# The leftover tiles of the gated MLP on the two column halves of the array, in one PSUM bank, with a new turn order

## The chip, the cores and the metric

The kernel runs on one core of one Trainium2 chip. The metric is the time of one execution on the device in microseconds (us), the median of several runs. Five engines work side by side and are held in step by semaphores: TensorE (PE) for matmuls, VectorE (DVE), ScalarE (ACT), GpSimd (POOL), and SyncE (SP), which issues DMAs.

## What is computed

The input X holds 4 sequences of 1024 tokens of 256 numbers, in float32. Two blocks follow one another, each on a residual path with layer norms around it:

```
x = x + layernorm(attn(layernorm(x)))     # 16 heads of 16: gated linear attention, running sums along the sequence
x = x + layernorm(ffn(layernorm(x)))      # two layers:

def _layer(x, ...):
    h = shift_token(x)                    # half of the columns come from the token before
    q, k, v = split(h @ wqkv)             # 8 heads of 64
    ... l2norm, rotary, local attention over windows of 128 and the one before
    x = x + o @ wo
    h = layernorm(shift_token(x)) * lg + lb
    h = h @ w1 + b1                       # 256 -> 2 x 682
    a, g = split(h)
    x = x + (a * gelu(g)) @ w2 + b2       # 682 -> 256
```

HID = 682 is what matters here: five tiles of 128 columns and a leftover of 42, for the value a and for the gate g.

## The kernel before

The four sequences are four units, each cut into 8 chunks of 128 tokens. Each unit has its own tiles and its own PSUM tile of two banks (`psum0` to `psum3`, 1024 columns; BANK = 512 is where the second begins). A chunk passes through a fixed list of steps: the linear attention (xT, qT, kT, tok, s1a, s1b, cum, gcT, o1, shift, tok2, s2a, s2b, o2, cproj), then for each of two layers h (transpose), v, qk, rotary, qkT (transposes), sA and sB (scores), p0 to p3 (transposes of the softmax), rdT, av, wo, xs, h2T, and the MLP: w1g and w1a for tiles 0 to 3, w1g2 and w1a2 for tiles 4 and 5, and w2.

The units are threads A, B, C and D, that is `psum0` to `psum3`. No scheduler runs on the chip: for each engine a string in PERIOD says whose turn it is, letter by letter, and BEGIN says where in its list of steps each thread stands when a round begins (the second number is by how many chunks it is ahead). `walk` writes the first and last rounds out and puts the rounds between them into a loop. Within its string an engine takes the steps strictly in order; a step that waits holds up all those behind it.

In the MLP each matmul has the weights as its stationary tile (128 rows by 128 or, for tile 5, 42 columns) and the tokens, `hT`, as the moving one. The gate's results go to the first bank and the value's to the second. ACT adds the gate's bias and takes the gelu into `big` (gelu, gelu2); DVE then adds the value's bias and multiplies (L1191, hid, hid2). w1g2 waits for gelu, w1a2 for hid, and w2 for hid2. P is 128, HALF is 64, HLAST is 42, HT is 6 and KD, the number of contraction halves, is 2.

Of the kernel before, what the change touches and what calls it, by code (L numbers as in the profile page):

```python
# [6 lines left out]
ALU = mybir.AluOpType  # L7
# [3 lines left out]
P = 128  # L11
D = 256
KD = D // P
# [7 lines left out]
HALF = P // 2  # L21
# [7 lines left out]
HID = 682  # L29
HT = (HID + P - 1) // P  # L30
HLAST = HID - (HT - 1) * P
# [14 lines left out]
def layered(names):  # L46
# [28 lines left out]

THREADS = {"A": 0, "B": 1, "C": 2, "D": 3}
PERIOD = {
    "sp": "BACBCCCDABDABCDDCDADBAABA",
    "pool": "BDBCBBACACABDDDDCCCDBBBBCAAACDCBBBAAAACBBAACCDACCCCDACBDADBBBAADADCACDBBDDCCCDDDACBADBBAADDD"
          "AA",  # L80
    "act": "CAAAAACDBABBBBBCABCCBADDBDBCACCCCBCACACBCBABAACBDCADDDDBDAAAAADDBAACBBBCABCDDCABDDCCDADBCCCA"
          "ACBADBDCDDBDDDBBCDACBCDDBADAACABABDBBCACADDBDDBDADACBABBDCCCCCDD",
    "pe": "DCACDDAACCADBCBCDBACBDCBCDCCABCDABDDBCBCCBBACBABAACABABCACABBBAAADCCBCDBCADCADBADDCADACAADDC"
          "AADBBACDACCADBBAADDCBDCDABDBDCADBDBACCABCCAADBDBCBCDBCBDDCBDDBCDDACADBDCCDBACDDDCADBCDABCAAB"
          "CBBDAADADABDBDABABCABACBABBDCBACCDBD",
    "dve": "BABADDCCBBBDAABCADCAACDBCBBABBADDBCDBCDDADBCCCBCCBCADBBACCBCBCCAAABCACBBABCBAABABCAACADDDDBB"
          "BBBAAACACCADDBBDDAACAADCDDBAACACBDCACCCDAABDDABBCCCCCDDCCBDABCBBACADCDDCCDDABDDBACADDBCAADCC"
          "DDBBBDBBADADDCBCBADACDBBDDADDDDAABBCABCCADDACABDDDBCBBACDDCBADBCCAADADAC",
}
BEGIN = {  # L90
# [5 lines left out]
}  # L96


# [14 lines left out]
def build(nc, x, table, q1T, k1T, k2T, gw, sw, cT, wqkv, qs, ks, wo, lg, lb, w1, b1, w2, b2, out):  # L113
    with ExitStack() as ctx:
# [17 lines left out]
        w1_s = [sb(f"w1_{l}", KD, 2 * HID) for l in range(DEPTH)]  # L132
# [3 lines left out]
        b1a, b1g = ([sb(f"{n}_{l}", HT) for l in range(DEPTH)] for n in ("b1a", "b1g"))  # L136
# [12 lines left out]
        big = per_unit("big", 2048)  # L149
        K, V = per_unit("K", 3, AT, P), per_unit("V", 3, INNER)  # L150
        qT = per_unit("qT", KD * 2 * (P + 1))
        hT = per_unit("hT", KD, P + 1)
# [40 lines left out]
        BANK = 512  # L193
# [460 lines left out]
        def _(pe):  # L654
# [36 lines left out]
            def stage(s, l, u):  # L691
                S = psum[u]
# [145 lines left out]
                elif s in ("p0", "p1", "p2", "p3"):  # L838

                    i = int(s[1])  # L840
                    pe.wait_ge(act_done[u], at(act_done, u, f"e{i}_{l}"))
                    if i < 2:
                        pe.wait_ge(dve_done[u], at(dve_done, u, f"m3_{l}"))
                    else:
                        out_of_bank = act_done if i == 2 else dve_done
                        pe.wait_ge(out_of_bank[u], at(out_of_bank, u, f"p{i - 2}_{l}"))
                    keys = seen(u, l, prog.first[u])[1]
                    for h in range(2):
                        for n in range(keys.start, keys.stop):
                            c0 = (i % 2) * BANK + (2 * h + n) * P  # L850
                            p0 = 512 * i + (2 * h + n) * P
                            ins = tr(S[:, c0:c0 + P], big[u][:, p0:p0 + P], ident[:, :])  # L852
                    ins.then_inc(*I(u, f"{s}_{l}"))
                    yield
                elif s == "rdT":
                    pe.wait_ge(dve_done[u], at(dve_done, u, f"p3_{l}"))
                    pe.wait_ge(pool_done[u], at(pool_done, u, f"rdb_{l}"))
                    for t in range(AT):
                        ins = tr(S[:, BANK + t * P:BANK + (t + 1) * P], rdb[u][:, t * P:(t + 1) * P], ident[:, :])
                    ins.then_inc(*I(u, f"rdT_{l}"))  # L860
                    yield
                elif s == "av":
                    pe.wait_ge(act_done[u], at(act_done, u, f"p2_{l}"))
                    slots, keys = seen(u, l, prog.first[u])
                    for t in range(AT):
                        for n in range(keys.start, keys.stop):
                            for r in range(2):
                                h = 2 * t + r
                                ins = mm(S[r * AD:(r + 1) * AD, t * P:(t + 1) * P],  # L869
                                         V[u][:, WINDOW[l].start + n, h * AD:(h + 1) * AD],  # L870
                                         big[u][:, 256 * h + n * P:256 * h + (n + 1) * P],
                                         start=n == keys.start, stop=n == keys.stop - 1)
                    ins.then_inc(*I(u, f"av_{l}"))
                    yield
                elif s == "wo":
                    pe.wait_ge(dve_done[u], at(dve_done, u, f"oT_{l}"))
                    for t in range(AT):
                        ins = mm(S[:, BANK:BANK + D], oT[u][:, t, :], wo_s[l][:, t, :], start=t == 0, stop=t == AT - 1)  # L878
                    ins.then_inc(*I(u, f"wo_{l}"))
                    yield  # L880
                elif s == "xs":

                    pe.wait_ge(dve_done[u], at(dve_done, u, f"x_{l}"))
                    if again(u):
                        pe.wait_ge(row_kept[l][u], prog.chunk[u] * 16)
                    ins = mm(S[:, 0:P], shift[:, :], X[u][:, P:D], start=True, stop=prog.first[u],
                             skip_group_check=True)
                    if again(u):
                        rows = slice(QUAD * u, QUAD * u + 1)
                        ins = mm(S[0:QUAD, 0:P], ident[rows, QUAD * u:QUAD * (u + 1)], row127[l][rows, :],  # L890
                                 start=False, stop=True, skip_group_check=True)
                    ins.then_inc(*I(u, f"xs_{l}"))
                    yield
                elif s == "h2T":
                    pe.wait_ge(dve_done[u], at(dve_done, u, f"hn_{l}"))
                    for k in range(KD):
                        ins = tr(S[:, k * P:(k + 1) * P], hn[u][:, k * P:(k + 1) * P], ident[:, :])
                    ins.then_inc(*I(u, f"h2T_{l}"))
                    yield
                elif s in ("w1g", "w1a", "w1g2", "w1a2"):  # L900

                    if s == "w1g":
                        pe.wait_ge(act_done[u], at(act_done, u, f"h2T_{l}"))
                    elif s == "w1g2":
                        pe.wait_ge(act_done[u], at(act_done, u, f"gelu_{l}"))
                    elif s == "w1a2":
                        pe.wait_ge(dve_done[u], at(dve_done, u, f"hid_{l}"))
                    c, o = (0, HID) if s[2] == "g" else (BANK, 0)
                    for n, j in enumerate(HID_TILES[s[3:]]):
                        m = P if j < HT - 1 else HLAST  # L910
                        for k in range(KD):
                            ins = mm(S[0:m, c + n * P:c + (n + 1) * P], w1_s[l][:, k, o + j * P:o + j * P + m],  # L912
                                     hT[u][:, k, 1:P + 1], start=k == 0, stop=k == KD - 1)
                    ins.then_inc(*I(u, f"{s}_{l}"))
                    yield
                elif s == "w2":
                    pe.wait_ge(dve_done[u], at(dve_done, u, f"hid2_{l}"))
                    for j in range(HT):
                        m = P if j < HT - 1 else HLAST
                        ins = mm(S[:, 0:D], big[u][0:m, 768 + j * P:768 + (j + 1) * P], w2_s[l][0:m, j, :],  # L920
                                 start=j == 0, stop=j == HT - 1)
                    ins.then_inc(*I(u, f"w2_{l}"))
                    yield
# [5 lines left out]
        def _(dve):  # L929
# [49 lines left out]
            def stage(s, l, u):  # L979
# [203 lines left out]
                elif s in ("w1a", "w1a2"):  # L1183
# [4 lines left out]
                    dve.wait_ge(act_done[u], at(act_done, u, f"gelu{n}_{l}"))  # L1188
                    for i, j in enumerate(HID_TILES[n]):
                        m = P if j < HT - 1 else HLAST  # L1190
                        ins = v.scalar_tensor_tensor(big[u][0:m, 768 + j * P:768 + (j + 1) * P],  # L1191
                                                     S[0:m, BANK + i * P:BANK + (i + 1) * P], b1a[l][0:m, j:j + 1],
                                                     big[u][0:m, j * P:(j + 1) * P], ALU.add, ALU.mult)
                    ins.then_inc(*I(u, f"hid{n}_{l}"))
                    yield
                elif s == "w2":
# [60 lines left out]
```

## Time and profile before

| | |
|---|---|
| median of 3 runs | 2199.42 us (2198.47 to 2205.74) |
| the profiled execution | 2201.61 us, span from first to last instruction 2199.0 us |
| PE busy | 2055.4 us, 93% of the span |
| DVE busy | 1612.4 us, 73% |
| ACT / POOL busy | 1034.8 us / 643.7 us |
| mean granted clock of PE | 0.975 of 2.4 GHz |

A matmul in float32 stands in the trace as two records, a transpose as one. A record's duration holds the way through the array; records overlap, and the distance between two starts tells what one costs. In a form such as 128*42 128x128 the first pair is the stationary tile (rows * columns), the second the result's or the moving tile's size. A row of the timeline gives start and length in us, engine, line, what is written and read, the form, how many records, and in brackets the idle time of the engine ahead of it and what ended it. A row of the stretches gives the limits, the length, the busy time and count of PE, PE's weight loads, DVE, ACT and POOL, then PE's mean granted clock, the DMA share and GB/s.

### The profile page before, as it was taken

To read this page: it belongs to the slowest core of one execution; us is meant where nothing else is said; L and a number is where in the kernel's file an instruction comes from. 1 tells how busy PE (TensorE), PEld (TensorE's weight loads), DVE (VectorE), ACT (ScalarE), POOL (GpSimd) and SP (SyncE) were. 2 spreads that over 40 slices of the span, in tenths; PEclk is the share of its full clock that TensorE was granted. 3 is DMA by queue.
4 is the path that set the end of the run, shared out by engine and by line. 5 is a ranking of instruction groups with operands and counts; after the bars stand their busy time and mean duration, and the time that the engine had idled before them with its cause. 6 is when DMAs were issued, how large, how long until landed. Compare 5 with 4: busy or idle time off the path is not lost.

```text
span 2199.0 us, 44222 instructions
## 1 busy us (share of the span) xinstructions
PE 2055.4 (93%) x14704; PEld 1493.3 (68%) x14704; DVE 1612.4 (73%) x4864; ACT 1034.8 (47%) x2546; POOL 643.7 (29%) x898
## 2 busy tenths in 40 slices
PE   5889998999989999899998999989999999999997
PEld 3467765777657776577766777667776677756776
DVE  5776689567885668856698567985679866888653
ACT  2255634555345643456434564255542556435552
POOL 3333233223332223322233313333123322333221
PEclk8899999999999999999999999999999999999998
DMA  6000010001000010000100001000010000100000
GB/s 204 1 20 32 27 33 1 30 23 37 23 11 20 25 36 23 16 15 25 36 23 20 11 25 47 12 20 11 25 50 9 20 20 26 41 6 20 20 33 17
DMA packets 46593, 60.27 MB, mean 27 GB/s; under 512 B 11964, under 2 KB 28944, under 8 KB 46352
## 3 DMA queue, kind: packets, MB, share of 16 engines
q1 hardware_dynamic: 41744, 53.03, 7.1%
q10 hardware_dynamic: 4608, 4.20, 0.6%
q8 instruction: 130, 2.13, 0.4%
q14 instruction: 111, 0.91, 0.1%
HBM read 19.43 MB, written 4.19 MB: 11 GB/s over the span
## 4 chain that ended last, share of the span: by engine, by line
PE 63%; issue 17%; DVE 13%; POOL 3%; ACT 3%; DMA 0%; POOLq 0%; DVEq 0%; ACTq 0%
PE psum L912 9%; PE psum L811 8%; PE psum L920 5%; PE psum L801 5%; PE psum L878 5%; PE psum L869 4%; PE psum L852 4%; PE psum L665 3%; PE psum L834 3%; PE psum L679 2%; PE psum L818 2%; ACT big L526 2%; PE psum L785 2%; PE psum L714 2%; PE psum L687 1%
## 5 line engine op out<-in xcount | busy, mean ns | idle before, releaser
L912 PE MATMUL psum<-hT,w 128*128 128x128 f32 (+1 forms) x3072 | 399.8, 280 | 1.3 <-ACT hT L526 1.1
L912 PEld LDWEIGHTS psum<-hT,w 128*128 128x128 f32 (+1 forms) x3072 | 351.9, 180 | 46.4 <-issue 26.5
L403 POOL TENSOR_TENSOR rstd<-ve,mhalf 128x1 f32<-128x1 f32 x192 | 112.6, 588 | 774.0 <-DVE ve L951 441.4
L526 ACT ACTIVATE big<-big,gr 128x256 f32<-128x256 f32 (+1 forms) x512 | 293.6, 577 | 18.6 <-DVE gr L1139 14.3
L495 POOL TENSOR_TENSOR zz<-zz,mhalf 128x16 f32<-128x16 f32 x64 | 186.2, 2909 | 207.4 <-DVE zz L1093 207.4
L811 PE MATMUL psum<-wqkv,hT 128*128 128x512 f32 x512 | 236.4, 603 | 1.8 <-ACT V L526 1.8
L526 ACT ACTIVATE big<-psum 128x1024 f32<-128x1024 f32 (+2 forms) x192 | 135.1, 713 | 137.0 <-PE psum L811 81.1
L526 ACT ACTIVATE hT<-psum 128x256 f32<-128x256 f32 x128 | 48.7, 381 | 314.3 <-PE psum L792 284.1
L1133 DVE CUSTOM_DVE_ANT_0 big<-psum,band 128x256 f32<-128x256 f32 (+1 forms) x512 | 187.0, 403 | 11.1 <-issue 11.1
L920 PE MATMUL psum<-w,big 128*128 128x256 f32 (+1 forms) x768 | 193.4, 393 | 0.7 <-DVE big L1191 0.7
L526 ACT ACT_TABLE_LOAD x146 | 187.3, 1283 | 13.9 <-PE psum L696 11.3
L526 ACT ACTIVATE big<-psum,b1g 128x128 f32<-128x128 f32 (+1 forms) x384 | 112.4, 367 | 161.5 <-PE psum L912 160.4
L1191 DVE SCALAR_TENSOR_TENSOR big<-psum,b1a,big 128x128 f32<-128x128 f32 (+1 forms) x384 | 109.5, 343 | 104.4 <-PE psum L912 103.1
L811 PEld LDWEIGHTS psum<-wqkv,hT 128*128 128x128 f32 x512 | 97.5, 195 | 122.5 <-issue 114.3
L526 ACT ACTIVATE qT<-psum 128x512 f32<-128x512 f32 (+1 forms) x160 | 89.3, 558 | 170.5 <-PE psum L818 74.7
L920 PEld LDWEIGHTS psum<-w,big 128*128 128x128 f32 (+1 forms) x768 | 135.3, 189 | 47.6 <-issue 33.3
L959 DVE TENSOR_TENSOR big<-psum,tri 128x1024 f32<-128x1024 f32 x128 | 154.5, 1212 | 6.3 <-PE psum L665 5.8
L665 PE MATMUL psum<-big,V 64*128 64x512 f32 x512 | 142.1, 639 | 16.9 <-DVE VE L1055 11.5
L801 PE MATMUL psum<-wqkv,hT 128*128 128x512 f32 x256 | 137.3, 662 | 8.5 <-ACT hT L526 8.5
L852 PE MATMUL psum<-ident,big 128*128 128x128 f32 x960 | 134.7, 280 | 9.0 <-DVE gr L1133 6.8
L834 PE MATMUL psum<-K,qT 64*128 64x256 f32 (+1 forms) x1024 | 135.9, 390 | 7.1 <-DVE gr L1133 3.7
L852 PEld LDWEIGHTS psum<-ident,big 128*128 128x128 f32 x960 | 109.3, 143 | 48.0 <-issue 21.5
(144 smaller groups left out, 3704.9 us busy)
## 6 DMA issues: line engine op xcount, KB each, us to landing
K<-K SPq DMA_DIRECT2D x64, 256.0 KB, 2.3
V<-V SPq DMA_DIRECT2D x64, 256.0 KB, 2.5
K<-x SPq DMA_DIRECT2D x32, 128.0 KB, 2.4
x<-x SPq DMA_DIRECT2D x32, 128.0 KB, 2.2
out<-V ACTq DMA_DIRECT2D x32, 128.0 KB, 1.7
wqkv<-wqkv SPq DMA_DIRECT2D x2, 1536.0 KB
w<-w SPq DMA_DIRECT2D x2, 1364.0 KB
w<-w SPq DMA_DIRECT2D x2, 640.0 KB
```

The costliest lines, as they stand in the source:

```text
L403: g.tensor_tensor(rstd[u][:, :], ve[u][:, :], mhalf[:, 0:1], ALU.pow).then_inc(*I(u, name))
L495: g.tensor_tensor(rnorm[u][:, :], ssq[u][:, :], mhalf[:, :], ALU.pow).then_inc(*I(u, f"rnorm_{l}"))
L526: return nc.scalar.activation(out_, in_, func, **kw)
L665: ins = mm(psum[u][:, r * BANK:(r + 1) * BANK], k_rows[u][rows, t, :], sc[u][rows, BANK * t:BANK * (t + 1)], start=True, stop=True)
L801: ins = mm(S[:, 0:INNER], hT[u][:, k, 1 - k:1 - k + P], wqkv_s[l][:, k, 2 * INNER:3 * INNER], start=k == 0, stop=k == KD - 1)
L811: ins = mm(S[:, n * BANK:(n + 1) * BANK], hT[u][:, k, 1 - k:1 - k + P], wqkv_s[l][:, k, n * INNER:(n + 1) * INNER], start=k == 0, stop=k = ...
L834: ins = mm(S[:, c0 + P * keys.start:c0 + P * keys.stop], qrT[u][rows, i, :], K[u][rows, slots, i, :], start=True, stop=True)
L852: ins = tr(S[:, c0:c0 + P], big[u][:, p0:p0 + P], ident[:, :])
L912: ins = mm(S[0:m, c + n * P:c + (n + 1) * P], w1_s[l][:, k, o + j * P:o + j * P + m], hT[u][:, k, 1:P + 1], start=k == 0, stop=k == KD - 1)
L920: ins = mm(S[:, 0:D], big[u][0:m, 768 + j * P:768 + (j + 1) * P], w2_s[l][0:m, j, :], start=j == 0, stop=j == HT - 1)
L959: v.tensor_tensor(kept_scores(u, half).rearrange("p (h n) -> p h n", h=LPT), psum[u][:, :].rearrange("p (h n) -> p h n", h=LPT), tri[:, No ...
L1133: ins = v.tensor_tensor_reduce(big[u][:, 256 * h + P * keys.start:256 * h + P * keys.stop], S[:, c0 + P * keys.start:c0 + P * keys.stop], ...
```

## The change

Tile 5 of the gate and tile 5 of the value, 42 columns each, are both computed in w1g2 now. Their results stand in the first bank at columns 128 to 255: the gate's in partitions 0 to 41, as before, and the value's in partitions 64 to 105, so the two use the two column halves of the array, turn by turn. w1a2 keeps the value's tile 4 alone. DVE reads the value's leftover from its new place. All strings of PERIOD and BEGIN are new too; of these a line stands here, the rest below by its effect.

```diff
 PERIOD = {
...
-    "pe": "DCACDDAACCADBCBCDBACBDCBCDCCABCDABDDBCBCCBBACBABAACABABCACABBBAAADCCBCDBCADCADBADDCADACAADDC"
...
+    "pe": "CBADABDABACBCDBABDBDDCDCADABCBBCBAACABADACDABDBADDCACCBBADABBDACDBDCAADBDCADBAADACCBCCADCCAA"
...
 BEGIN = {
...
-    "pe": {"A": (0, 1), "B": (0, 1), "C": (43, 0), "D": (8, 1)},
...
+    "pe": {"A": (0, 1), "B": (48, 0), "C": (6, 1), "D": (47, 0)},
...
@@ -907,10 +907,17 @@
                         pe.wait_ge(dve_done[u], at(dve_done, u, f"hid_{l}"))
                     c, o = (0, HID) if s[2] == "g" else (BANK, 0)
                     for n, j in enumerate(HID_TILES[s[3:]]):
-                        m = P if j < HT - 1 else HLAST
+                        if j == HT - 1:
+                            continue
                         for k in range(KD):
-                            ins = mm(S[0:m, c + n * P:c + (n + 1) * P], w1_s[l][:, k, o + j * P:o + j * P + m],
+                            ins = mm(S[:, c + n * P:c + (n + 1) * P], w1_s[l][:, k, o + j * P:o + (j + 1) * P],
                                      hT[u][:, k, 1:P + 1], start=k == 0, stop=k == KD - 1)
+                    if s == "w1g2":
+
+                        for k in range(KD):
+                            for p0, o in ((0, HID), (HALF, 0)):
+                                ins = mm(S[p0:p0 + HLAST, P:2 * P], w1_s[l][:, k, o + HID - HLAST:o + HID],
+                                         hT[u][:, k, 1:P + 1], start=k == 0, stop=k == KD - 1, skip_group_check=True)
                     ins.then_inc(*I(u, f"{s}_{l}"))
                     yield
                 elif s == "w2":
@@ -1188,9 +1195,10 @@
                     dve.wait_ge(act_done[u], at(act_done, u, f"gelu{n}_{l}"))
                     for i, j in enumerate(HID_TILES[n]):
                         m = P if j < HT - 1 else HLAST
-                        ins = v.scalar_tensor_tensor(big[u][0:m, 768 + j * P:768 + (j + 1) * P],
-                                                     S[0:m, BANK + i * P:BANK + (i + 1) * P], b1a[l][0:m, j:j + 1],
-                                                     big[u][0:m, j * P:(j + 1) * P], ALU.add, ALU.mult)
+                        a = S[0:m, BANK + i * P:BANK + (i + 1) * P] if j < HT - 1 else S[HALF:HALF + m, P:2 * P]
+                        ins = v.scalar_tensor_tensor(big[u][0:m, 768 + j * P:768 + (j + 1) * P], a,
+                                                     b1a[l][0:m, j:j + 1], big[u][0:m, j * P:(j + 1) * P],
+                                                     ALU.add, ALU.mult)
                     ins.then_inc(*I(u, f"hid{n}_{l}"))
                     yield
                 elif s == "w2":
```

The rows below are PE's instructions in the order of the program, with the buffers' numbers: `psum2` or `hT2` is unit 2's. A count is of matmuls here. Lines after the MLP's matmuls have moved: L912 before is L913 after, the leftover's is L919, and w2's L920 is L927.

First place: the program's end on PE. Before, the last rows are unit 2's alone, from rdT (L859) to w2:

```order
L859 MATMUL psum2<-ident,qT2 128x128 x4
L869 MATMUL psum2<-big2,V2 64x128 x16
L878 MATMUL psum2<-wo_1,big2 128x256 x4
L886 MATMUL psum2<-X2,shift 128x128
L890 MATMUL psum2<-row127_1,ident 32x128
L897 MATMUL psum2<-ident,hn2 128x128 x2
L912 MATMUL psum2<-hT2,w1_1 128x128 x18
L912 MATMUL psum2<-hT2,w1_1 42x128 x2
L912 MATMUL psum2<-hT2,w1_1 128x128 x2
L912 MATMUL psum2<-hT2,w1_1 42x128 x2
L920 MATMUL psum2<-w2_1,big2 128x256 x6
```

In the changed kernel the last rows are those of units 1 and 3; the twelve from xs of unit 3 (L890) on:

```order
L890 MATMUL psum3<-row127_1,ident 32x128
L913 MATMUL psum1<-hT1,w1_1 128x128 x16
L897 MATMUL psum3<-ident,hn3 128x128 x2
L913 MATMUL psum1<-hT1,w1_1 128x128 x2
L919 MATMUL psum1<-hT1,w1_1 42x128 x4
L913 MATMUL psum1<-hT1,w1_1 128x128 x2
L913 MATMUL psum3<-hT3,w1_1 128x128 x8
L927 MATMUL psum1<-w2_1,big1 128x256 x6
L913 MATMUL psum3<-hT3,w1_1 128x128 x10
L919 MATMUL psum3<-hT3,w1_1 42x128 x4
L913 MATMUL psum3<-hT3,w1_1 128x128 x2
L927 MATMUL psum3<-w2_1,big3 128x256 x6
```

The two leftover rows of 2 matmuls in a pass have become one of 4, ahead of the value's tile 4, and two units take turns up to the last one's MLP.

Second place: the linear attention's end, in the last round ahead of the loop, where h (L792), v (L801) and qk (L811) of the first layer begin. Before, from unit 0's cproj (L785) on:

```order
L785 MATMUL psum0<-cw,hn0 128x256 x2
L792 MATMUL psum1<-ident,X1 128x128 x2
L801 MATMUL psum1<-wqkv_0,hT1 128x512 x2
L811 MATMUL psum1<-wqkv_0,hT1 128x512 x4
L792 MATMUL psum0<-ident,X0 128x128 x2
L801 MATMUL psum0<-wqkv_0,hT0 128x512 x2
L811 MATMUL psum0<-wqkv_0,hT0 128x512 x4
L818 MATMUL psum3<-ident,big3 128x128 x8
```

In the changed kernel, from unit 2's h on:

```order
L792 MATMUL psum2<-ident,X2 128x128 x2
L785 MATMUL psum0<-cw,hn0 128x256 x2
L801 MATMUL psum2<-wqkv_0,hT2 128x512 x2
L811 MATMUL psum2<-wqkv_0,hT2 128x512 x4
L751 MATMUL psum1<-ident,hn1 128x128 x2
L673 MATMUL psum1<-qT1,S11 128x128 x2
L679 MATMUL psum1<-big1,VE1 32x128 x16
L687 MATMUL psum1<-VE1,K1 128x128 x2
L792 MATMUL psum0<-ident,X0 128x128 x2
L665 MATMUL psum3<-big3,V3 128x512 x2
L801 MATMUL psum0<-wqkv_0,hT0 128x512 x2
```

Unit 1's and unit 0's h, v and qk stood in one block; now another unit's steps stand between each unit's h and v.

Third place, same round: unit 0's transposes of q and k (L818) and its first scores (L834). Before:

```order
L834 MATMUL psum1<-K1,qT1 128x256 x4
L725 MATMUL psum2<-ident,V2 128x128 x2
L818 MATMUL psum0<-ident,big0 128x128 x8
L834 MATMUL psum3<-K3,qT3 128x256 x4
L665 MATMUL psum2<-big2,V2 128x512 x2
L834 MATMUL psum0<-K0,qT0 128x256 x4
```

In the changed kernel:

```order
L834 MATMUL psum2<-K2,qT2 128x256 x4
L818 MATMUL psum0<-ident,big0 128x128 x8
L834 MATMUL psum0<-K0,qT0 128x256 x4
L763 MATMUL psum3<-ident,hT3 128x128 x2
L665 MATMUL psum1<-big1,V1 128x512 x2
L725 MATMUL psum3<-ident,V3 128x128 x2
```

Two steps of other units stood between unit 0's transposes and its first scores; now none does.

## Rows read from the trace of the kernel before

**Rows 1.** The page: busy share of PE; the span in 40 slices.

```profile
PE 2055.4 (93%) x14704; PEld 1493.3 (68%) x14704; DVE 1612.4 (73%) x4864; ACT 1034.8 (47%) x2546; POOL 643.7 (29%) x898
...
PE   5889998999989999899998999989999999999997
...
PEclk8899999999999999999999999999999999999998
```

**Rows 2.** Stretches of a round, and the last 35 us.

```profile
1085.00:1105.00 20.00, 16.83 (x142) 13.84 (x140) 13.38 (x34) 4.68 (x12) 6.91 (x12) 0.83 0.22 70
1145.00:1165.00 20.00, 17.18 (x125) 9.38 (x125) 18.72 (x48) 4.36 (x7) 9.26 (x16) 1.00 0.00 1
1165.00:1185.00 20.00, 17.65 (x116) 11.64 (x116) 19.39 (x48) 7.62 (x15) 9.98 (x6) 0.91 0.01 2
1245.00:1285.00 40.00, 39.98 (x273) 29.45 (x271) 28.11 (x70) 25.00 (x56) 13.17 (x13) 1.00 0.07 27
2164.00:2199.00 35.00, 21.53 (x119) 16.90 (x118) 9.93 (x31) 5.04 (x11) 3.41 (x5) 0.77 0.08 27
```

**Rows 3.** Groups by line and form: busy us, mean ns of one | idle before.

```profile
L912 PE MATMUL psum<-hT,w 128*128 128x128 f32 x2560 | 329.7, 280 | 1.3 <-ACT hT L526 1.1 <-DVE big L1191 0.2
...
L869 PE MATMUL psum<-big,V 128*64 128x128 f32 x1920 | 122.3, 277 | 0.0
...
L912 PE MATMUL psum<-hT,w 128*42 128x128 f32 x512 | 81.2, 280 | 0.0
...
L526 ACT ACTIVATE qT<-psum 128x512 f32<-128x512 f32 x128 | 76.9, 601 | 108.8 <-PE psum L818 74.7 <-PE psum L859 34.1
```

**Rows 4.** Timeline of PE, in the MLP stretch of a round.

```profile
1331.39 1.95 PE L912 MATMUL psum<-hT,w 128*128 128x128 f32 x16
1333.18 0.39 PE L886 MATMUL psum<-X,shift 128*128 128x128 f32 x2
1333.49 0.40 PE L890 MATMUL psum<-row,ident 1*32 1x128 f32 x2
...
1336.54 0.38 PE L897 MATMUL psum<-ident,hn 128*128 128x128 f32 x2
1336.76 1.17 PE L912 MATMUL psum<-hT,w 128*128 128x128 f32 x8
...
1345.88 1.03 PE L834 MATMUL psum<-K,qT 64*128 64x256 f32 x8
1346.84 1.28 PE L912 MATMUL psum<-hT,w 128*128 128x128 f32 x8
1348.04 3.05 PE L920 MATMUL psum<-w,big 128*128 128x256 f32 x12
1351.03 1.09 PE L852 MATMUL psum<-ident,big 128*128 128x128 f32 x8
```

**Rows 5.** Timeline of PE, around the loop's turn and behind it.

```profile
1358.79 0.71 PE L673 MATMUL psum<-qT,S 128*128 128x128 f32 x4 [3.07 <-issue]
...
1369.94 1.97 PE L869 MATMUL psum<-big,V 128*64 128x128 f32 x32
1371.84 0.44 PE L725 MATMUL psum<-ident,V 128*128 128x128 f32 x2
```

**Rows 6.** Timeline of PE, the last 100 us.

```profile
2117.62 2.95 PE L920 MATMUL psum<-w,big 128*128 128x256 f32 x12
2120.50 1.09 PE L852 MATMUL psum<-ident,big 128*128 128x128 f32 x8
...
2167.46 0.63 PE L859 MATMUL psum<-ident,qT 128*128 128x128 f32 x4 [2.28 <-POOL qT L500]
...
2190.28 3.05 PE L920 MATMUL psum<-w,big 128*128 128x256 f32 x12 [0.69 <-DVE big L1191]
```

**Rows 7.** Waits of PE: us in total, times, longest.

```profile
PE psum L792 <- DVE X L956: 12.9, 9, 2.1
...
PE psum L801 <- ACT hT L526: 8.5, 16, 0.6
```

More of the change, by code:

```diff
@@ L77 @@
 PERIOD = {
[L78 to L82, printed above, removed]
-    "pe": "DCACDDAACCADBCBCDBACBDCBCDCCABCDABDDBCBCCBBACBABAACABABCACABBBAAADCCBCDBCADCADBADDCADACAADDC"
[L84 to L88, printed above, removed]
+    "sp": "DDDBDABCAACCDCBBDACAACBBA",
+    "pool": "CBBCDACBBBDDABBDADBAACCCCDDAABAAABDCCADADDBCBABBDDDCBDAACCBADAACCBADCBCDABBBCBCDCDCDAACDBADA"
+          "AC",
+    "act": "ACBAAACABADBDDCBABADBBBBABADDDBDBDCCDBCADABDACDACCADAAAACCCCACABBDBCDADCCABACDCBBBBCBDDADDDB"
+          "AABCCADCCCCDACAACAABBCBBADCBABCDDBBDCBCDDCABCBBCADACDBDDCDDBDCDA",
+    "pe": "CBADABDABACBCDBABDBDDCDCADABCBBCBAACABADACDABDBADDCACCBBADABBDACDBDCAADBDCADBAADACCBCCADCCAA"
+          "DBCABCDABCDACDCABCCACABCDCADBCDBABDABDBAABCDBCBADCBADCCDCCADCCAABCBCDBBCABACBCBADBBCADCDDCDB"
+          "ABDBDACDDACCBBAADCADCBBADADDBBDDCBDD",
+    "dve": "BADBBCDDCAAAAADBBAACCBBDBBDBCABDDACDDDABBCBBADABCACBABCABDCBCDCAABDADADADADCBDBCDCBCDCAAAADA"
+          "DBCCAADBAADCCBBACDCCABABDBDCBDADDADCCACABBBBBCDDCDDDCABBADDBBDDABCDBCCCBCAAABAACCBDDCCBACADC"
+          "CAABDCCCCBABDAABDCBABBCBBDCDCCCCBBDACBBAADDDDCDCCABDDABDBDCCACCDABDDAAAC",
 }
 BEGIN = {
[5 rows of a table removed]
[5 rows of a table added]
 }
```

8 rows, old and new, of the table BEGIN are left out of this document.

## Prediction

> **What bounds the kernel now.** I read the page's busy shares first, then its slices, then stretches of one round of the loop. TensorE (PE) is busy 2055.4 of 2199 us, and the slices show it at nine tenths nearly everywhere but at the very start and end [rows 1]. A round has two kinds of stretch [rows 2]. In the MLP and softmax stretch PE is busy 39.98 of 40 us while VectorE (DVE) has 28.11: there PE alone sets the pace, and PE time taken out is time won. In the linear attention stretch DVE has 18.72 and 19.39 of 20 us and PE 17.18 and 17.65: there PE waits for DVE, and a shorter PE step wins nothing. All that the edit removes (w1g2 and w1a2 are MLP steps) lies in the first kind. At the loop's turn PE stands 3.07 us for "issue" [rows 5], and the window around an earlier turn has PE at 16.83 of 20 with a granted clock of 0.83 [rows 2]; that turn stays, so it costs nothing new.
>
> **The leftover tiles.** There are 4 units x 8 chunks x 2 layers = 64 passes through the MLP. A matmul of this kernel is two records in the trace; before, each pass has one leftover tile in w1g2 and one in w1a2, four records each: 512 records of 128x42, as long as a full 128x128 record would be (280 ns from start to end) [rows 3]. What counts is the time from one start to the next. Sixteen full records of w1g take from 1331.39 to 1333.18, 1.79 us, so 0.112 us each; a step of four full and four leftover records takes from 1346.84 to 1348.04, 1.20 us, though eight records would be 0.90 [rows 4]. The 0.30 is the array changing shape. It can be taken apart: two full records ahead of a step of 32 columns take 0.31 (1333.18 to 1333.49), two ahead of a full step 0.22 (1336.54 to 1336.76), so leaving a shape costs 0.09 [rows 4]; a w2 step behind a leftover takes 2.99 us (1348.04 to 1351.03) [rows 4], one behind a full-array step 2.88 (2117.62 to 2120.50) [rows 6], so entering one costs 0.11.
>
> *w1a2.* Its leftover goes away. Of the 1.20 us remain four full records, 0.45, and 0.10 for entering from the row-halves of the scores ahead of it: 0.65 saved, and 0.11 at the step behind, together 0.76 us a pass. 64 x 0.76 = 48.6 us would be the whole gain if every such visit stood between full-array steps.
>
> *w1g2.* Four leftover records become eight, in four pairs on the two column halves. The nearest row is av, which alternates between the same halves, in one bank too: 32 records from 1369.94 to 1371.84 are 1.90 us, 0.059 each [rows 5], against 0.112 alone. Eight are 0.47, what four alone take (0.45). I cost this at nothing; if the pairs do not overlap it is 4 x 0.112 x 64 = 28.7 us (a rival below). The Trainium skill (TensorE: Matmul & The Clock Gate, Part 3: Packing small matmuls, "The mechanism") says that a weight load overlaps a matmul in flight only where the row group differs; two column halves share all rows, and by that rule the pairs would go one behind the other and this step would cost those 28.7 us. Row L869 does not agree, as 0.059 us a record leaves no room for it.
>
> *DVE.* The leftover's multiply reads partitions 64 to 105 of the other bank: same shape, same count. It waits for the same two steps as before. Nothing.
>
> **The order.** Visits do not all stand between full-array steps, and the new order moves neighbours, so I counted the changes of shape over PE's whole order: 1043 before; 946 if only the edit were made; 985 in the changed kernel. So 58 go, and 39 that the edit alone would have saved come back. The sum by streaming and shape: 64 x 4 x 0.112 = 28.7 us, and 58 x 0.09 (leaving alone) = 5.2 to 58 x 0.20 = 11.6: 34 to 40 us. I take **38**, since the steps entered are mostly plain matmuls, which pay both ends.
>
> *Waits.* PE waited 12.9 us for DVE X at L792 (h) and 8.5 us for ACT hT at L801 (v) [rows 7]. The second piece of order above shows why: unit 1's h, v and qk stood directly behind one another, then unit 0's. Now unit 2's v has unit 0's cproj ahead of it and unit 0's v a pair of scores, and h stands further from its own cproj: up to 21 us could go. Against that, the third piece: unit 0's first scores now stand directly behind its own transposes, and ScalarE must copy two tiles of 128x512 between them, 601 ns each [rows 3]: 1.2 us x 8 chunks, some 10 us. And part of what is won ahead of a DVE that is full (19.39 of 20) only moves to the next wait. Net from -10 to +16 (2 us a round, if that stretch loses as much as a third of its present PE idle time of 2.82 + 2.35 us again); I take **-4**.
>
> *The end.* In the last 35 us PE is busy 21.53 at a mean clock of 0.77 [rows 2]: unit 2 is alone from 2167.46 on, each step waiting for the one before, until PE ends at 2193.33 [rows 6]. Of the 13.5 us idle, 5.7 lie behind the last matmul (final norm and store) and stay; 7.8 are waits between steps. The first piece of order shows units 1 and 3 alternating there now, so each covers the other until the last MLP; with the clock at its upper level in part of it. Between 0 and 11 us; I take **-5**.
>
> **The sum.** The profiled execution took 2201.6 us (span 2199.0). 2201.6 - 38 - 4 - 5 = 2154.6. It lies 2.2 above the median of the three runs, 2199.42, so against that median: **2152 us**, 2.1% less.
>
> **Rivals.** First, the new order's waits eat the gain: the time ends between 2193 and 2206 (0.3% either way, about what a measurement of this kernel can tell from no change). For it: PE's margin in the linear attention stretch hangs on DVE, and the steps there are ordered anew. Against: it takes 41 to 54 us, 5 to 7 us in each of 8 rounds, as much as PE's whole idle time in those two windows again. A milder form gives back 20 to 40 us: 2172 to 2193.
>
> Second, the edit doesn't do what it says: pairs on the two halves go one behind the other, streaming saves nothing, and only the changes of shape and the end are won: 2152 + 28.7 = 2181. L869 at 0.059 us speaks against it plainly.
>
> Third, on the other side: DVE becomes the bound. Its place is the stretch from the first masked scores to the last cproj; units 0 and 2 now pass it first, units 1 and 3 behind them, and every microsecond by which DVE's queue falls further behind there is one of PE. It has 1.9 us left of 40 in the two windows [rows 2]. It decides from 6.7 us more per round: 8 x 6.7 = 54 us, to 2206 and over; 8 us a round gives 2216. Against: the DVE work there is the same, and the steps of units 1 and 3 that now lie between (out-projection and MLP of the chunk before) load PE far more than DVE.
>
> Fourth, better than forecast: the same mixing takes 2 to 3 us a round from the waits in that stretch, beside the -4: 2125 to 2135.
>
> **How the numbers follow.** The forecast within 2135 to 2172 gets 0.61; better than 2135, 0.11; given back in part or halves that do not overlap, 2172 to 2193, 0.13 (0.03 of it the halves); no difference 0.07; slower 0.08. Faster is the sum of the first three, 0.85. The range 2125 to 2188 leaves out the 0.15 at and above no difference, a bit of the partial case and little below.
>
> **What the profile would show.** Leftover records of L919 still 512, in pairs a few ns apart; w1a2 of four records taking 0.45 to 0.55 us; a w1g2 of twelve records as long as before, some 1.2 us. PE busy lower by about 40 us with the MLP stretch still full. L801's waits near nothing, a new one of about 1 us for L834 behind ACT K in each round. Fewer than 10 us between the waits of the last 35 us, with two units in them. I am wrong if w1g2 grows by 0.4 us, if PE's idle time in the linear attention stretch rises by over 5 us a round, or if the loop's turn, now between other steps, stands longer than its 3 us.

## The result and the profile after

The changed kernel takes **2104.27 us** (median of 4 runs, 2103.07 to 2108.37) against 2201.38 us in the same session: a ratio of 0.9561, 95% interval 0.9538 to 0.9583, 97 us less. The forecast was 2152, with a range from 2125 to 2188. The direction was right; the size was not: the gain is twice the one forecast.

The page of the profiled execution (2105.0 us, span 2103.1), with the lines that answer to [rows 1], and its mean clock:

```profile
PE 1983.0 (94%) x14704; PEld 1448.1 (69%) x14704; DVE 1612.1 (77%) x4864; ACT 1028.9 (49%) x2535; POOL 637.1 (30%) x898
...
PE   5899999999999999999999999999999999999998
...
PEclk8999999999999999999999999999999999999999
```

```profile
core 0: 2103.1 us, clock 0.989
```

PE is busy for 72.4 us less (2055.4 to 1983.0) and idle for 23.5 us less (143.6 to 120.1); together that is the 95.9 us by which the span shrank. DVE does the same work (1612.4 and 1612.1). The mean granted clock rose from 0.975 to 0.989. In the traces the clock stands at one of two levels, 1.2 or 2.4 GHz, so a mean c over a span T means 2 x (1 - c) x T at the lower one: 110 us before, 46 us after, to some 2 us as the mean is rounded.

The MLP in a round, timeline of PE, against [rows 4]:

```profile
1051.34 0.61 PE L913 MATMUL psum<-hT,w 128*128 128x128 f32 x4
1051.88 0.64 PE L919 MATMUL psum<-hT,w 128*42 128x128 f32 x8
1052.46 1.13 PE L665 MATMUL psum<-big,V 64*128 64x512 f32 x4
...
1061.16 0.64 PE L919 MATMUL psum<-hT,w 128*42 128x128 f32 x8
1061.73 0.44 PE L763 MATMUL psum<-ident,hT 128*128 128x128 f32 x2
1062.09 0.71 PE L913 MATMUL psum<-hT,w 128*128 128x128 f32 x4
1062.63 0.38 PE L725 MATMUL psum<-ident,V 128*128 128x128 f32 x2
```

The merged leftovers take 0.58 us (1051.88 to 1052.46) and 0.57 (1061.16 to 1061.73) for eight records, and a w1a2 behind a full-array step 0.54 (1062.09 to 1062.63). Both are as forecast. The two records of a pair start 7 ns apart (1051.884 and 1051.891).

The largest waits of PE after, against [rows 7] (total us, times, longest):

```profile
PE psum L818 <- DVE big L1124: 23.6, 18, 1.6
PE psum L744 <- issue: 12.7, 5, 3.2
PE psum L859 <- POOL qT L500: 12.2, 9, 1.5
...
PE psum L834 <- ACT K L526: 10.3, 10, 1.3
```

L792 and L801 have left this list, and L834 behind ScalarE's copy has grown from 3.3 us to 10.3, 1.0 us a time, as forecast; the turn of the loop (issue) is nearly the same. Not forecast are L818 and L859, 36 us together, where before they had 9.5. Nor is it forecast that three other waits would go or shrink; before, they were:

```profile
PE psum L665 <- DVE VE L1055: 11.5, 11, 1.4
PE psum L751 <- POOL hn L440: 9.0, 9, 1.6
PE psum L785 <- DVE V L966: 7.8, 15, 2.0
```

After, L665 no longer waits for this step and L785 not at all, and L751 has 1.3 us left.

The two programs in four parts each, cut where PE's rounds begin (limits, length, busy time and count of PE, PEld, DVE, ACT, POOL, then PE's clock); first before, then after:

```profile
0.00:278.90 278.90, 237.67 (x1603) 167.50 (x1603) 191.47 (x602) 122.18 (x320) 86.14 (x159) 0.95 0.17 56
278.90:1901.90 1623.00, 1546.69 (x11162) 1127.76 (x11162) 1218.15 (x3648) 780.98 (x1908) 477.78 (x637) 0.98 0.07 23
1901.90:2164.10 262.20, 249.59 (x1824) 181.17 (x1823) 192.85 (x585) 126.58 (x308) 76.37 (x99) 0.99 0.06 22
2164.10:2199.00 34.90, 21.43 (x119) 16.88 (x118) 9.93 (x31) 5.04 (x11) 3.41 (x5) 0.76 0.08 27
```

```profile
0.00:258.20 258.20, 222.64 (x1556) 158.04 (x1556) 188.13 (x589) 116.13 (x308) 85.07 (x157) 0.96 0.19 61
258.20:1821.30 1563.10, 1496.92 (x11181) 1095.52 (x11181) 1219.32 (x3650) 779.68 (x1902) 471.69 (x636) 0.99 0.07 24
1821.30:2075.10 253.80, 242.33 (x1830) 177.66 (x1828) 193.00 (x585) 126.62 (x308) 76.70 (x99) 1.00 0.07 23
2075.10:2103.10 28.00, 21.07 (x142) 16.86 (x140) 11.63 (x42) 6.42 (x17) 3.62 (x6) 0.94 0.08 29
```

The six full rounds give 59.9 of the 95.9 us, the start 20.7, the stretch behind the rounds 8.4 and the very end 6.9. PE's idle time, length less busy time, falls by 10.1, 5.7, 1.1 and 6.5 us. The parts do not hold quite the same work, as the units stand further apart or closer at each cut.

### The profile page after: what moved, and what is told of

Read it like the earlier page. It is cut to its first block, busy times and chain, and to the rows that moved or that the text cites. A ratio compares the mean times of both kernels' runs of the same rounds, so it can differ in the third digit from the quotient of the medians.

```text
span 2103.1 us, 44216 instructions
## 1 busy us (share of the span) xinstructions
PE 1983.0 (94%) x14704; PEld 1448.1 (69%) x14704; DVE 1612.1 (77%) x4864; ACT 1028.9 (49%) x2535; POOL 637.1 (30%) x898
## 4 chain that ended last, share of the span: by engine, by line
PE 42%; issue 31%; DVE 16%; POOL 8%; ACT 2%; DMA 0%; POOLq 0%; DVEq 0%; SPq 0%; ACTq 0%
PE psum L913 6%; PE psum L869 5%; PE psum L927 4%; PE psum L811 4%; PE psum L878 4%; PE psum L852 3%; PE psum L834 3%; PE psum L801 2%; DVE big L966 2%; ACT big L526 2%; PE psum L665 2%; DVE zz L1097 1%; DVE big L1113 1%; PE psum L859 1%; POOL rstd L403 1%
## 5 line engine op out<-in xcount | busy, mean ns | idle before, releaser
L913 PEld LDWEIGHTS psum<-hT,w 128*128 128x128 f32 x2560 | 302.4, 191 | 36.6 <-issue 31.7
L913 PE MATMUL psum<-hT,w 128*128 128x128 f32 x2560 | 323.8, 278 | 1.1 <-ACT hT L526 0.9
L811 PE MATMUL psum<-wqkv,hT 128*128 128x512 f32 x512 | 232.4, 596 | 0.0
L1199 DVE SCALAR_TENSOR_TENSOR big<-psum,b1a,big 128x128 f32<-128x128 f32 (+1 forms) x384 | 116.2, 344 | 117.1 <-ACT big L526 89.6
L927 PE MATMUL psum<-w,big 128*128 128x256 f32 (+1 forms) x768 | 192.9, 393 | 1.0 <-DVE big L1199 1.0
L811 PEld LDWEIGHTS psum<-wqkv,hT 128*128 128x128 f32 x512 | 94.7, 190 | 111.0 <-issue 107.8
L927 PEld LDWEIGHTS psum<-w,big 128*128 128x128 f32 (+1 forms) x768 | 135.3, 189 | 48.7 <-issue 25.1
L500 POOL TENSOR_TENSOR qT<-gr,ones 128x512 f32<-128x512 f32 x64 | 70.9, 1107 | 321.0 <-DVE gr L1160 321.0
L665 PE MATMUL psum<-big,V 64*128 64x512 f32 x512 | 145.8, 651 | 18.7 <-DVE big L966 9.2
L834 PE MATMUL psum<-K,qT 64*128 64x256 f32 (+1 forms) x1024 | 138.6, 388 | 13.1 <-ACT K L526 10.3
L1097 DVE TENSOR_REDUCE zz<-big 128x16 f32<-128x1024 f32 x64 | 77.5, 1212 | 68.7 <-ACT big L526 68.7
```

Of the source, the lines that this page charges most:

```text
L665: ins = mm(psum[u][:, r * BANK:(r + 1) * BANK], k_rows[u][rows, t, :], sc[u][rows, BANK * t:BANK * (t + 1)], start=True, stop=True)
L811: ins = mm(S[:, n * BANK:(n + 1) * BANK], hT[u][:, k, 1 - k:1 - k + P], wqkv_s[l][:, k, n * INNER:(n + 1) * INNER], start=k == 0, stop=k = ...
L834: ins = mm(S[:, c0 + P * keys.start:c0 + P * keys.stop], qrT[u][rows, i, :], K[u][rows, slots, i, :], start=True, stop=True)
L913: ins = mm(S[:, c + n * P:c + (n + 1) * P], w1_s[l][:, k, o + j * P:o + (j + 1) * P], hT[u][:, k, 1:P + 1], start=k == 0, stop=k == KD - 1)
```

## The experiments

Each ratio is against runs of the kernel before in the same session on the same chip; diffs are excerpts, and "..." stands for code left out.

**The edit in the old order.** The MLP of the changed kernel under PERIOD and BEGIN of before.

> The new MLP steps in the turn order of before. By the sum of streaming and changes of shape over that order (1043 changes become 946) PE is given 43 us less. If the edit brings just its own PE time, and the new order the rest, this run stands at 2201 - 43 = 2158 us (2150 to 2168), with about as much time at the lower clock as before (115 us). If instead the freed PE time also removes clock falls and waits in any order, it stands near 2110 to 2130 with about half of that time at the lower clock. If the column halves or the one bank cost something unseen, it stands above 2170.

Against the kernel before, its edit is the two pieces of code of the MLP and of DVE's read that the change shows, and nothing else.

Measured: 2165.54 us, ratio 0.9844 (0.9827 to 0.986): 34 us less.

```profile
core 0: 2164.2 us, clock 0.975
```

```profile
PE 2017.6 (93%) x14704; PEld 1465.6 (68%) x14704; DVE 1622.3 (75%) x4864; ACT 1033.1 (48%) x2546; POOL 644.2 (30%) x898
```

PE's busy time falls by 37.8 us and its idle time rises by 3; the clock's mean is that of before, and L792 still waits 12.9 us. So the edit brings its own PE time, some less than the sum of 43, and nothing else that shows.

**The order alone.** The MLP of before under the new PERIOD and BEGIN.

> The MLP steps of before in the new turn order. The order raises the changes of shape from 1043 to 1097, worth 8 us more by the sum. If the new order by itself takes away waits and clock falls worth some 60 us, this run stands at 2104 + 45 = 2149 us (2140 to 2160), with some 50 us at the lower clock and about 120 us of PE idle time. If the order only works together with the edit, it stands at 2185 to 2210, with about 115 us at the lower clock.

Against the changed kernel, its edit takes those two pieces of code back.

Measured: 2145.61 us, ratio 0.9757 (0.9741 to 0.9774): 54 us less.

```profile
core 0: 2143.6 us, clock 0.987
```

```profile
PE 2026.3 (95%) x14704; PEld 1474.5 (69%) x14704; DVE 1602.7 (75%) x4864; ACT 1028.6 (48%) x2535; POOL 644.2 (30%) x898
```

The order alone takes 26.3 us of idle time and 29.1 us of busy time from PE although it changes the array's shape 54 times more. The clock's mean is 0.987: 56 us at the lower level in place of 110. The two parts, 34 and 54, make 88 of the 97 us. The other 9 have no run of their own: in the new order the edit takes 112 changes of shape away and in the old 97, which is a part of it, and the three intervals leave some 7 us either way.

**Both leftovers in one column half.**

> The changed kernel, but both leftovers in the first column half, one behind the other: the value's in columns 256 to 383 of the same bank. Same visits, same order. If the two halves overlap as av's do, eight records of 0.112 us now take 28.7 us more over 64 passes: 2104 + 29 = 2133 us (2125 to 2138), and the leftover's eight records last 1.0 us in place of 0.57. If the gain of the merged visit is in the changes of shape alone, the time stays at 2104 (2098 to 2112).

```diff
-for k in range(KD):
-    for p0, o in ((0, HID), (HALF, 0)):
-        ins = mm(S[p0:p0 + HLAST, P:2 * P], ...)
+for c0, o in ((P, HID), (2 * P, 0)):
+    for k in range(KD):
+        ins = mm(S[0:HLAST, c0:c0 + P], ...)
...
-a = ... else S[HALF:HALF + m, P:2 * P]
+a = ... else S[0:m, 2 * P:3 * P]
```

Measured: 2125.22 us, ratio 0.9661 (0.9644 to 0.9677): 21 us more than the changed kernel. The group of the leftover's records, by line and form, first here, then in the changed kernel:

```profile
L919 PE MATMUL psum<-hT,w 128*42 128x128 f32 x512 | 68.7, 276 | 0.0
```

```profile
L919 PE MATMUL psum<-hT,w 128*42 128x128 f32 x512 | 41.1, 280 | 0.0
```

1.07 us a pass against 0.64: the 0.43 us are the overlap of the halves, 27.6 us over 64 passes, of which 21 reach the end. The halves work side by side.

**w2 without a change of shape.** The last 42 rows of w2 become 128, with zeros in the others, so the sum is the same.

> The changed kernel, with w2's leftover (42 rows of hidden units) taken over all 128 rows against rows of zeros in w2, so that w2 never leaves the full array's shape; the result is the same sum. If a change of shape costs PE what the rows before gave (0.09 for leaving and 0.1 for entering), each of the 64 w2 steps is 0.20 to 0.39 us shorter and the time falls by 12 to 25 us, to 2080 to 2092. If the changes of shape hide behind something else, or the waits of the linear attention stretch take it back, it stays at 2104 (2098 to 2110).

```diff
+g.memset(w2_s[l][:, HT - 1, :], 0.0).then_inc(zeroed, 1)
...
+sp.wait_ge(zeroed, DEPTH)     # ahead of the load of the weights
...
-m = P if j < HT - 1 else HLAST
-ins = mm(S[:, 0:D], big[u][0:m, ...], w2_s[l][0:m, j, :], ...)
+ins = mm(S[:, 0:D], big[u][:, ...], w2_s[l][:, j, :], ...)
```

Measured: 2090.4 us (2080.95 to 2094.92), ratio 0.9495 (0.9466 to 0.9524), 14 us under the changed kernel. The group of w2's matmuls, first here, then in the changed kernel:

```profile
L929 PE MATMUL psum<-w,big 128*128 128x256 f32 x768 | 180.4, 385 | 1.0 <-DVE big L1201 1.0
```

```profile
L927 PE MATMUL psum<-w,big 128*128 128x256 f32 (+1 forms) x768 | 192.9, 393 | 1.0 <-DVE big L1199 1.0
```

The same 768 records of the same columns are busy 12.5 us less, 0.20 a pass, which is what the forecast's rows give for leaving and entering once. The four runs of this one program differ by more than usual, and with the clock: 2080.95 us at a mean of 0.992, 2089.3 and 2091.5 at 0.987, 2094.92 at 0.981. So between the fastest and the slowest, 46 us more at the lower level (0.011 x 2 x 2090), worth up to 23 at half speed, stand beside 14 us of time.

**The loop of the kernel before, written out.**

> The kernel before with its loop written out, nothing else. At each turn of the loop PE stands some 3 to 4 us for issue, and 6.8 us at the lower clock follow at five of them (34 of the 115 us). If the turn is the cause, both go: 12 to 17 us of waiting and 10 to 17 us of slower matmuls, 2200 - 27 = 2173 us (2166 to 2182), with some 80 us at the lower clock. If the lower clock there comes from the work around the turn, only the waiting goes: 2184 to 2190, 115 us as before. If fetching the longer program costs as much as the turns, 2198 or over.

```diff
-with eng.Fori(first_full, last_full + 1) as c:
-    period(c, number=False)
+for c in range(first_full, last_full + 1):
+    period(c)
```

Measured: 2169.52 us, ratio 0.9853 (0.9834 to 0.9871), 30 us less.

```profile
core 0: 2168.7 us, clock 0.979
```

```profile
PE 2044.9 (94%) x14704; PEld 1485.2 (68%) x14704; DVE 1609.6 (74%) x4864; ACT 1034.5 (48%) x2546; POOL 642.8 (30%) x898
```

The wait for issue is gone, idle time is 19.8 us less (123.8), and the clock recovers to 0.979 only: 91 us at the lower level. Time and mechanism agree with the first case for the waiting, and in part for the clock: the stretches at the lower level behind the turns, which are four in the trace and not five, 27 us, are gone, and others have come.

**The loop of the changed kernel, written out.**

> The changed kernel with its loop written out. Five turns of about 2.5 us wait (12.7 us at L744) and 3.4 to 6.8 us at the lower clock behind four of them (17 to 24 of 50 us). If the turn is the cause, 2104 - 13 - 8 = 2083 us (2078 to 2090), and the lower clock is left at the start and the end alone, some 30 us. If only the waiting goes: 2090 to 2094. If fetching costs it: 2102 or over.

The edit is the same. Measured: 2077.95 us, ratio 0.9432 (0.941 to 0.9453), 26 us less than the changed kernel.

```profile
core 0: 2077.3 us, clock 0.992
```

Its largest waits of PE:

```profile
PE psum L818 <- DVE big L1124: 24.0, 18, 1.6
PE psum L859 <- POOL qT L500: 12.1, 9, 1.5
```

L744 behind issue has left the list; the lower clock is down to 33 us. This is the first case, with the time just at the edge of its range.

**Work put into a wait.** Three matmuls whose results nothing reads, ahead of unit 1's first h, in the kernel before.

> The kernel before with three matmuls added in front of unit 1's h in the first layer, whose results nothing reads: 8 x 3 x 0.43 = 10.4 us of PE work, put where PE waits 1.4 us for DVE in each round, ahead of the place where the clock falls. If the clock falls because PE idles there, the falls behind it (3.4 us once or twice a round) go, and the time is the same or falls by up to 10 us though work was added: 2190 to 2200, under 105 us at the lower clock. If the clock does not hang on this wait, the lower clock stays at 110 to 120 us and the time is 2199 to 2210.

```diff
...
 elif s == "h":
+    if not l and u == 1:
+        for i in range(3):
+            mm(S[:, 0:D], ident[:, :], cw[:, 0, :], start=True, stop=True)
     pe.wait_ge(dve_done[u], ...)
...
```

Measured: 2191.68 us, ratio 0.9956 (0.994 to 0.9972): **8 us faster with 10 us more work.** Page, clock, and the wait at h (L795 here):

```profile
PE 2050.4 (94%) x14752; PEld 1495.7 (68%) x14752; DVE 1614.0 (74%) x4864; ACT 1034.9 (47%) x2546; POOL 643.8 (29%) x898
```

```profile
core 0: 2187.0 us, clock 0.981
```

```profile
PE psum L795 <- DVE X L959: 2.1, 1, 2.1
```

The wait at h falls from 12.9 us to 2.1, and the mean clock is 0.981: 83 us at the lower level, not 110. In a round, the six added records now stand ahead of h, and h follows without a gap:

```profile
1423.12 1.46 PE L792 MATMUL psum<-cw,ident 128*128 128x256 f32 x6
1424.67 0.44 PE L795 MATMUL psum<-ident,X 128*128 128x128 f32 x2
```

**The control.** The same three matmuls ahead of unit 1's second h, where PE has next to no gap: in the kernel before the second layer's h waits 0.3 us in the whole program. They stand behind the wait instruction here, and ahead of it in the fill.

> The control of the fill: the same three matmuls, 10.4 us in all, but ahead of unit 1's h in the second layer, where PE works without a gap in each round. If the first fill won because it stood in a wait and kept the clock up, this one wins nothing: 2200 + 10 = 2210 us (2206 to 2214), with 105 to 120 us at the lower clock. If any added work lifts the clock, or moving units against each other was what helped, it stands at 2190 to 2202 with less than 100 us.

```diff
...
     pe.wait_ge(dve_done[u], ...)
+    if l and u == 1:
+        for i in range(3):
+            mm(S[:, 0:D], ident[:, :], cw[:, 0, :], start=True, stop=True)
...
```

Measured: 2217.03 us, ratio 1.0064 (1.0047 to 1.0082): 14 us slower, 3 us over the range of the first case.

```profile
core 0: 2215.4 us, clock 0.975
```

```profile
PE psum L795 <- DVE X L959: 12.8, 9, 2.1
```

The clock and the wait at the first h stay as before. Between these two runs it is the place of the added work that decides, not the work.

**Written out, and w2 over all rows.**

> The changed kernel with the loop written out and w2 over all 128 rows. If the two are independent, the sum of both: 2104 - 14 - 21 = 2069 us (2062 to 2078). If w2's shorter steps are given back in waits or clock, as the spread of that run (2081 to 2095) lets one think, about 2080 to 2088.

The edit is those of both runs together. Measured: **2059.74 us** (2058.76 to 2063.99), ratio 0.9359 (0.9338 to 0.938), the fastest of all and 2 us under the expected range: 44 us under the changed kernel, a little more than the two edits one by one (14 and 26).


## Why the prediction was wrong

The mechanism of the edit was right, its size near. The leftover visit of w1a2 went and w1g2 stayed as long as it was (the records above); the halves overlap (21 to 28 us in the run with one half). The edit alone measures 34 us where streaming and shape sum to 43 in the old order, and 41 us lie between the order alone and the changed kernel; the forecast took 38 for it with the new order's added changes of shape. The rule of the Trainium skill that was weighed there (TensorE: Matmul & The Clock Gate, Part 3: Packing small matmuls, "The mechanism") does not hold here: with one row group the two halves still take 0.64 us a pass, not 1.07.

**The step that failed is the new order's: the term "Waits", taken as -4 between -10 and +16, which with "The end" (-5) gave 9 us, where the order alone measures 54.** In the profile the sign that failed is PE's busy time: about 40 us less was forecast, and it is 72.4. One by one:

- *The waits.* PE's idle time fell by 23.5 us, 6.5 of it at the end; the other 17 stand against the term's 4 and lie outside its bounds. The forecast read two waits that the new order takes away and one that it brings, and all three came so. It also said that part of the gain would move to the next wait, and it did (L818 and L859, 26 us more). What it had no price for is the other waits that the new order takes away: L665 behind DVE's VE, L785 and L751, 27 us together. The edit alone keeps these three and L792 and L801 (49 us together, as the kernel before); the order alone keeps 1.2 us of them.
- *The clock.* The forecast gave it a part of one term, the end, and called the loop's turn unchanged; no term held the matmuls at the lower level in the rounds. The sum's largest missing part is here. Added up over every stretch at the lower level, first before, then after, then with the fill (length, then each engine's busy time in it):

```profile
sum 112.04, PE 93.49 PEld 61.53 DVE 62.81 ACT 23.68 POOL 38.05; mean PE 4.45 PEld 2.93 DVE 2.99 ACT 1.13 POOL 1.81
sum 47.50, PE 39.36 PEld 27.36 DVE 24.96 ACT 16.08 POOL 10.89; mean PE 4.92 PEld 3.42 DVE 3.12 ACT 2.01 POOL 1.36
sum 81.66, PE 63.33 PEld 47.81 DVE 39.60 ACT 11.86 POOL 20.93; mean PE 4.52 PEld 3.41 DVE 2.83 ACT 0.85 POOL 1.50
```

  PE worked 93.5 us at the lower level before and 39.4 after; at half speed the 54 us less are worth 27, of which some 6 lie in the end. The other 45 of PE's 72.4 us are the edit (34 to 40 by the forecast's sum) and, by an estimate, 8 us for gaps: PE has 49 fewer in the trace (198 and 149), and the last record ahead of a gap counts as busy for 0.17 us that would overlap the next one (280 ns long, 112 from start to start). The order alone shows the same fall of the clock (46.9 us of PE's work at the lower level), the edit alone nearly none (92.0).
- *The end.* 34.9 us became 28.0, 6.9 less; this one was right.

That the clock belongs to a wait, and is not a second cause beside it, is shown for one wait by the fill and its control: work put into PE's wait takes 30 us from the lower level and 8 us from the time; the same work elsewhere costs 14 us and leaves the clock alone. With the fill PE's busy time is 5.0 us less with 10.4 us more work, 15.4 in all, and half of the 30.2 us that PE works less at the lower level is 15.1. The traces also show which stretches go. Of those at the lower level, the ones whose first matmul, running or next, is an h or a v are 8 in the kernel before, 8 with the edit alone and 9 in the control; there is 1 with the fill, and none with the order alone or in the changed kernel. In the kernel before, this is the place, in stretches and on the timeline:

```profile
1424.00:1431.60 7.60, 5.57 (x56) 3.48 (x54) 7.05 (x23) 0.04 (x1) 1.78 (x4) 1.00 0.01 2
1431.60:1435.00 3.40, 3.00 (x4) 1.46 (x5) 2.81 (x11) 1.84 (x3) 1.79 (x4) 0.50 0.00 0
```

```profile
1431.01 0.44 PE L792 MATMUL psum<-ident,X 128*128 128x128 f32 x2 [1.38 <-DVE X L956]
1432.00 3.48 PE L801 MATMUL psum<-wqkv,hT 128*128 128x512 f32 x4 [0.55 <-ACT hT L526]
```

```profile
1439.68 1.98 PE L801 MATMUL psum<-wqkv,hT 128*128 128x512 f32 x4 [0.55 <-ACT hT L526]
```

PE is busy 5.57 of 7.6 us ahead of the fall, with a gap of 1.38 us at h; the v behind it (L801) takes 3.48 us at the lower level, and the next unit's, at the upper, 1.98. The Trainium skill says it in a sentence (the same page, Part 1: The HAM clock gate): "the default state is throttled, and activity releases the throttle." The fill agrees with it: more work in this place, and 82 us at the lower level in place of 112.

The rivals: that the order's waits eat the gain, that the halves do not overlap, and that DVE becomes the bound did not happen. The fourth, better than forecast, was nearest, with 2125 to 2135 and a chance of 0.11, and even it was too small, as it had the waits without the clock.

What stays open: why a gap is followed by a fall in one place and not in another (with its loop written out, the kernel before lost the falls at the turns and got some others); whether the other waits that went, taken one by one, hold the clock as the one at h does; and how the 54 us of the order alone divide. Its 26.3 us of idle time and the clock's 23 (half of 93.5 - 46.9) leave 5, with the cost of 54 more changes of shape against them; that remainder was not taken apart.

## What to carry to other kernels

When a schedule by hand is replaced, price its waits twice: once as idle time, and once for the matmuls behind them that run at the lower clock. Count how much time the trace spends at that level before leaving the clock out of a sum. Where PE must wait for another engine, matmuls into a PSUM region that nothing reads can be a gain; where it does not wait they cost their full time and more (here 14 us for 10.4 of work).

## What the runs showed that was not expected

- A change of the array's shape costs PE about 0.09 us on leaving and 0.11 on entering, by the forecast's rows; taking w2's visit out of 64 passes won 14 us, 12.5 of them in w2's own records.
- Writing the loop out won 30 us in the kernel before and 26 in the changed one, in waiting for issue at the turns and at the lower clock; a cost of the longer program does not show.
- 10.4 us of matmuls whose results nothing reads made the kernel 8 us faster in one place and 14 us slower in another.
